# Attention queries and keys as two float32r parts in 64-row tiles, two heads side by side, in place of three bf16 parts

## What was changed

Queries and keys are split into two float32r parts, so that three products of parts (48 rows) take the place of six (96 rows); with the two parts of the row maximum the scores use 50 rows. The two heads of a pair lie in partitions 0 to 63 and 64 to 127, and their matmuls follow each other on the two halves of TensorE's rows. A task of the maxima takes heads of one half of the rows; the first tiles of both query halves share two tasks. One mask matmul serves all heads of a task, with the identity and the mask in float32r. Layer 0's split takes its high part from ScalarE's copy out of PSUM and its low part in one VectorE operation. The row maxima are no longer negated on VectorE (the extra rows of the keys hold -1), and take two operations for the parts where they took four. GpSimd has no part in the splits any more, and its setting of the rows of ones covers the whole keys' arena.

```diff
-Q_PART = [0, 0, 0, 1, 1, 2]
-K_PART = [0, 1, 2, 0, 1, 0]
+Q_PART = [0, 0, 1]
+K_PART = [0, 1, 0]
 TERMS = len(Q_PART)
 M_ROW = TERMS * DK
-KROWS = M_ROW + PARTS
-LOADED = 2 * TERMS * 16
+KROWS = M_ROW + HL
+ROW_TILES = 2
+PAIRS = GROUP // ROW_TILES
+ROWS = P // ROW_TILES
+LOADED = 2 * ROW_TILES * TERMS * 16
...
+    def tasks(kind, half, q, pairs):
+        return [(kind, half, q, i, list(range(p, p + pairs))) for p in range(0, PAIRS, pairs)
+                for i in range(ROW_TILES)]
+
     out = []
     for half in range(QH):
-        tasks = []
+        own = [] if half else tasks("both", QH - 1, 0, PAIRS)
         for q in range(KT):
-            n = min(GROUP, KT // (q + 1))
-            tasks += [("tail", half, q, list(range(h, h + n))) for h in range(0, GROUP, n)]
+            if q:
+                own += tasks("tail", half, q, min(PAIRS, KT // (q + 1)))
             if half:
-                tasks += [("full", half, q, [h]) for h in range(GROUP)]
-        out.append(tasks)
+                own += tasks("full", half, q, 1)
+        out.append(own)
...
-        qs = carve(qs_a, 0, [SLOTS, QH, GROUP, TILE], BF16)
-        ks = carve(ks_a, 0, [SLOTS, GROUP, T], BF16)
+        qs = over("qs", qs_at, [SLOTS, QH, PAIRS, TILE])
+        ks = over("ks", ks_at, [SLOTS, PAIRS, T])
...
                     for t in range(TERMS):
...
+                        for i in range(ROW_TILES):
+                            r = slice(ROWS * i + DK * t, ROWS * i + DK * (t + 1))
+                            sp.dma_start(
+                                qs[r, bass.ds(slot, 1)].bitcast(F32).rearrange("p o a j q -> p (o a j) q"),
+                                qd[L, Q_PART[t], bass.ds(unit, 1), i:QH * GROUP:ROW_TILES]
+                                .rearrange("o a d q -> d (o a) q")
+                            ).then_inc(s["ld"], 16)
...
             def max_task(L, unit, slot, what, bank):
...
-                for j, h in enumerate(heads):
-                    mm = pe.matmul(ps[:, bank, n * j:n * (j + 1)], qs[0:M_ROW, slot, half, h, P * q:P * (q + 1)],
-                                   ks[0:M_ROW, slot, 0 if L else h, at:at + n],
-                                   start=(j == 0), stop=(kind == "full"), skip_group_check=True)
-                if kind == "tail":
-                    for j, h in enumerate(heads):
-                        mm = pe.matmul(ps[:, bank, n * (j + 1) - P:n * (j + 1)], identb[:, :], causal[:, 0, :],
-                                       start=False, stop=True, skip_group_check=True)
+                kind, half, q, i, pairs = what
+                n = TILE if kind == "full" else P * (q + 1)
+                r = slice(ROWS * i, ROWS * i + M_ROW)
+                parts = [(half, j) for j in pairs] if kind != "both" else [(a, j) for a in range(QH) for j in pairs]
+                for k, (a, j) in enumerate(parts):
+                    at = 0 if kind == "full" else a * TILE
+                    mm = pe.matmul(ps[:, bank, n * k:n * (k + 1)], qs[r, slot, a, j, P * q:P * (q + 1)],
+                                   ks[r, slot, 0 if L else j, at:at + n],
+                                   start=(k == 0), stop=(kind == "full"), skip_group_check=True)
+                if kind != "full":
+                    m = len(parts)
+                    mm = pe.matmul(ps[:, bank, 0:n * m].rearrange("p (k n) -> p k n", n=n)[:, :, n - P:n],
+                                   identr[:, :], causal[:, 0:m, :], start=False, stop=True, skip_group_check=True)
...
             def scores(L, unit, slot, k, pair):
...
-                for h in (2 * pair, 2 * pair + 1):
-                    mm = pe.matmul(ps[:, 4 + h, 0:TILE - off], ks[0:KROWS, slot, 0 if L else h, P * j:P * (j + 1)],
-                                   qs[0:KROWS, slot, half, h, off:TILE], start=True, stop=True)
+                for i in range(ROW_TILES):
+                    r = slice(ROWS * i, ROWS * i + KROWS)
+                    mm = pe.matmul(ps[:, 4 + ROW_TILES * pair + i, 0:TILE - off],
+                                   ks[r, slot, 0 if L else pair, P * j:P * (j + 1)],
+                                   qs[r, slot, half, pair, off:TILE], start=True, stop=True)
                 mm.then_inc(s["sx"], 1)
...
             def split(L, n):
...
+                    for u in range(U):
+                        r = slice(0, rows[u])
+                        dve.wait_ge(s["q_hi"], U * n + u + 1)
+                        dve.tensor_tensor(parts[u][r, 1, :].bitcast(F32R), q[r, u, :], parts[u][r, 0, :],
+                                          ALU.subtract).then_inc(s["q_parts"], 1)
                 else:
                     for u in range(U):
                         dve.wait_ge(s["q_ev"], U * n + u + 1)
-                        if n >= 2:
-                            dve.wait_ge(s["q_out"][n % 2][u], OUT[u])
-                        dve.tensor_copy(parts[u][:, 0, :], q[:, u, :]).then_inc(s["q_hi"], 1)
-                for u in range(U + 1):
-                    if u < U:
-                        dve.wait_ge(s["q_rest"], U * n + u + 1)
-                        dve.tensor_copy(parts[u][0:rows[u], 1, :], q[0:rows[u], u, :]).then_inc(s["q_mid"], 1)
-                    if u:
-                        r = slice(0, rows[u - 1])
-                        dve.wait_ge(s["q_mid"], U * n + u)
-                        dve.tensor_tensor(parts[u - 1][r, 2, :], q[r, u - 1, :], parts[u - 1][r, 1, :],
-                                          ALU.subtract).then_inc(s["q_parts"], 1)
+                        dve.scalar_tensor_tensor(out=parts[u][:, 1, :].bitcast(F32R), in0=ps[:, 2 + u, :],
+                                                 scalar=(DK ** -0.5 if u < 2 else 1.0), in1=parts[u][:, 0, :],
+                                                 op0=ALU.mult, op1=ALU.subtract).then_inc(s["q_parts"], 1)
...
+                    half = what[1]
+                    high, low, row = mpart[:, half, 0, :], mpart[:, half, 1, :], ps[0:GROUP * KT, bank, 0:P]
+                    if not (isinstance(unit, int) and unit == 0):
+                        dve.wait_ge(s[f"mr{half}"], ROW_TILES * HL * 16 * unit)
+                    dve.tensor_copy(high.bitcast(F32R), row).then_inc(s["mc"], 1)
+                    dve.wait_ge(s["mc"], NMC * unit + MC[0] * half + half + 1)
+                    dve.tensor_tensor(low.bitcast(F32R), row, high, ALU.subtract).then_inc(s["mx_red"], 1)
...
-            def negate(s, unit, half, reduced):
...
-            def row_part(s, unit, half, j):
...
-                own.step(pool.memset(ks_a[96:P, 0:SLOTS * GROUP * T // 2].bitcast(BF16), 1.0))
+                pool.memset(ks[:, :, :, :].bitcast(F32), -1.0).then_inc(ones_set, 1)
...
-                        pool.tensor_tensor(qf[(n + L) % 2][0:rows, u, :], qf[(n + L) % 2][0:rows, u, :], qp[(n + L) % 2][u][0:rows, 0, :],
-                                           ALU.subtract).then_inc(s["q_rest"], 1)
```

More of the change, by code:

```diff
@@ L106 @@
 TURN_OF_HALF = [i for i, t in enumerate(TASKS) if t[0] == "turn"]
+assert TURN_OF_HALF[0] - max(i for i, t in enumerate(TASKS[:TURN_OF_HALF[0]]) if t[0] == "both" or t[1] == 0) > 3
 PV_LAG = 2
@@ L155, with uses_to_turn @@
 assert (NTASK - 1) % BANKS == 0
-MC = [5, 6]
+MC = [1, 2]
 NMC = sum(MC)
+def uses_to_turn(unit, half):
+    at = {first: [n for uses in bank_uses(first) for n, what in uses if what == TURN_OF_HALF[half]] for first in (0, 1)}
+    assert at[1][0] == at[0][0] - 1
+    return TURN_OF_HALF[half] + 1 if isinstance(unit, int) and unit == 0 else (unit - 1) * USES + NTASK + at[0][0]
 TERN = 12
@@ L322, in adaln_two_layers @@
             names = {}
-            for n in ("p_xn p_tr p_hT q_mm q_ev q_free q_roped q_hi q_rest q_mid q_parts v_mm v_ev qr_sw qr_cos "
+            for n in ("p_xn p_tr p_hT q_mm q_ev q_roped q_hi q_parts v_mm v_ev qr_sw qr_cos "
                       "ld mr0 mr1 mx_mm mx_red mc sx ex dg pv vb ac rcs "
@@ L415, in rows_out @@
                 def rows_out(unit, slot):
                     for half in range(QH):
[L418 to L422, removed]
+                        sp.wait_ge(s["mx_red"], uses_to_turn(unit, half))
@@ new lines, in rows_out @@
+                        for i in range(ROW_TILES):
+                            for part in range(HL):
+                                at = ROWS * i + M_ROW + part
+                                sp.dma_start(qs[at:at + 1, bass.ds(slot, 1), half].bitcast(F32)
+                                             .rearrange("p o j q -> p (o j q)").rearrange("p (a q) -> p a q", q=P),
+                                             mpart[PAIRS * KT * i:PAIRS * KT * (i + 1), half, part, :]
+                                             ).then_inc(s[f"mr{half}"], 16)
@@ L582, in max_task @@
                     half = what[1]
-                    pe.wait_ge(s["mc"], NMC * unit + (1 if half == 0 else MC[0] + 2))
+                    if half:
+                        pe.wait_ge(s["mc"], NMC * unit + MC[0] + 1)
```

(85 more changed lines are left out.)

59 lines of the change are left out of this document (24 added, 35 removed).

## The program it belongs to

```python
q = q / scale
scores = jnp.einsum('bqhd,bkhd->bhqk', q, k)
scores = jnp.where(causal_mask[None, None], scores, NEG)
attn = jax.nn.softmax(scores, axis=-1)
out = jnp.einsum('bhqk,bkhd->bqhd', attn, v).reshape(b, s, HIDDEN)
return out @ w_out
```

## The kernel as it stood

| | before |
|---|---|
| time, median of 3 runs | 1024.14 us (1019.91 to 1025.47) |
| profiled execution, its own time | 1023.01 us |
| its span | 1021.2 us |
| TensorE (PE) matmul busy | 900.2 us, 88% |
| TensorE weight loads (PEld) busy | 484.9 us, 47% |
| VectorE (DVE) busy | 770.3 us, 75% |
| ScalarE (ACT) busy | 466.0 us, 46% |
| GpSimd (POOL) busy | 322.8 us, 32% |
| granted TensorE clock, mean | 0.936 |
| DMA traffic | 48.22 MB |

### Profiler output for the unedited kernel

One profiled execution on the slowest core, in us unless ns is written; L12 is line 12 of the kernel. 1 busy time (PEld: TensorE's weight loads), 2 busy tenths in 40 slices (PEclk: granted clock), 3 DMA queues, 4 the chain that ended last, 5 costly groups with the idle time before them and its releaser, 6 DMA issues. The chain is left out here.

```text
span 1021.2 us, 17819 instructions
## 1 busy us (share of the span) xinstructions
PE 900.2 (88%) x5335; PEld 484.9 (47%) x5340; DVE 770.3 (75%) x1612; ACT 466.0 (46%) x678; POOL 322.8 (32%) x457
## 2 busy tenths in 40 slices
PE   6994999998999987889889659999999999588895
PEld 6652344443444453446456323443444434467775
DVE  6999898886988457563648998888888884567664
ACT  0430366665656634222112304666666666255442
POOL 5145121122221213643724531212122223034355
PEclk9997699999999999999989857999999999899998
DMA  8039624551350051000001442011111000000001
GB/s 294 23 111 162 119 31 56 64 64 34 38 58 2 2 192 60 12 0 1 1 0 39 97 97 40 15 29 40 41 40 33 8 1 2 1 1 0 22 22 41
DMA packets 43601, 48.22 MB, mean 47 GB/s; under 512 B 8081, under 2 KB 37905, under 8 KB 43281
## 3 DMA queue, kind: packets, MB, share of 16 engines
q1 hardware_dynamic: 43536, 47.35, 22.0%
HBM read 34.61 MB, written 12.32 MB: 46 GB/s over the span
## 5 line engine op out<-in xcount | busy, mean ns | idle before, releaser
L1093 DVE TENSOR_REDUCE mraw<-ps 128x1 f32<-128x512 f32 (+3 forms) x608 | 368.6, 653 | 37.8 <-PE ps L595 20.1
L883 ACT ACTIVATE shared<-ps 128x1024 f32<-128x1024 f32 (+3 forms) x384 | 297.2, 811 | 177.6 <-PE ps L606 175.4
L590 PE MATMUL ps<-ks_a,qs_a 96*128 96x512 bf16 (+3 forms) x768 | 232.0, 352 | 35.1 <-DVE mraw L1093 11.3
L1404 POOL TENSOR_SCALAR_AFFINE_SELECT shared<-shared 128x256 f32<-128x256 f32 x256 | 102.7, 407 | 428.0 <-ACT shared L883 424.6
L606 PE MATMUL ps<-qs_a,ks_a 99*128 99x512 bf16 (+3 forms) x768 | 181.5, 330 | 4.4 <-issue 3.1
L590 PEld LDWEIGHTS ps<-ks_a,qs_a 96*128 96x128 bf16 x768 | 71.5, 100 | 195.0 <-DVE mraw L1093 121.3
L624 PE MATMUL ps<-shared,vbuf 128*32 128x512 f32 (+3 forms) x1536 | 163.2, 498 | 0.5 <-POOL shared L1404 0.5
L689 PE MATMUL ps<-hT,qs_a 128*128 128x512 f32 x192 | 92.2, 631 | 12.0 <-DVE shared L1274 11.8
L606 PEld LDWEIGHTS ps<-qs_a,ks_a 99*128 99x128 bf16 x768 | 61.0, 98 | 69.8 <-ACT shared L883 41.1
L595 PE MATMUL ps<-causal,identb 128*128 128x128 bf16 x512 | 92.4, 234 | 0.0
L693 PE MATMUL ps<-hp,gu1r 128*128 128x512 f32 x256 | 64.7, 407 | 15.6 <-DVE qs_a L1326 8.4
(11 more groups left out here) (142 smaller groups left out, 1112.2 us busy)
## 6 DMA issues: line engine op xcount, KB each, us to landing
qs_a<-q_parts SPq DMA_DIRECT2D x96, 128.0 KB, 3.7
ks_a<-k_parts SPq DMA_DIRECT2D x48, 128.0 KB, 5.9
q_parts<-shared SPq DMA_DIRECT2D x16, 192.0 KB, 3.1
q_parts<-attn_a SPq DMA_DIRECT2D x16, 192.0 KB, 3.1
xres<-in_x SPq DMA_DIRECT2D x4, 512.0 KB, 13.1
ks_a<-in_guT SPq DMA_DIRECT2D x1, 2048.0 KB, 11.2
out<-xres SPq DMA_DIRECT2D x4, 512.0 KB, 2.9
attn_a<-in_wmod SPq DMA_DIRECT2D x1, 1536.0 KB, 7.0
```

The lines of the kernel that those rows point to most:

```text
L590: mm = pe.matmul(ps[:, bank, n * j:n * (j + 1)], qs[0:M_ROW, slot, half, h, P * q:P * (q + 1)], ks[0:M_ROW, slot, 0 if L else h, at:at + n ...
L883: act.activation(prob[:, k % RING, 2 * pair:2 * pair + 2, 0:TILE - off], ps[:, 4 + 2 * pair:6 + 2 * pair, 0:TILE - off], ACT.Exp).then_inc ...
L1093: dve.tensor_reduce(mraw[:, int(kind == "tail"), heads[0]:heads[-1] + 1, half * KT + q], ps[:, bank, 0:m * len(heads)].rearrange("p (h k) ...
L1404: pool.affine_select(out=v, in_=v, compare_op=ALU.is_ge, fill=0.0, base=0, pattern=[[0, 2], [1, P]], channel_multiplier=-1).then_inc(s["dg ...
```

## Timing with the edit

Slower: a run takes 26.6% more time than it did.

The changed kernel took 1302.9 us (median of 4 runs, 1288.77 to 1309.6) against 1024.81 us before (4 runs): a ratio of 1.266, 95% interval 1.2523 to 1.2798. It is 278 us slower where 62 us less was forecast. Executions more than 1.5% above the fastest of the same kernel are called slow and are left out of every ratio, while the medians given here hold them; the profiled execution of the changed kernel, 1309.6 us, is one of them.

The account below looks back on a forecast made before the run. TensorE was taken to set the pace in attention, VectorE close behind, and VectorE to limit the projections. 1024 us less 45 (attention) and 17 (projections) gave 962 us, 8 times in 10 between 918 and 1008 us.

Parts of the forecast that it names:

- TensorE sheds 4 us a unit: Attention: two heads side by side on the row halves, and fewer masks, take about 4 us off TensorE's 32 a unit.
- VectorE becomes the limit: Attention: VectorE needs some 26 us a unit and sets the pace; a unit takes about 29 us, saving 45 us.
- lighter splits give 17 us: Projections, limited by VectorE: layer 0 loses two casts, layer 1 one cast per piece; 17 us for both layers together.
- The step that failed: Attention on TensorE: a 512-column float32r matmul lasts as long as a bf16 one, 407 ns against 408.
- a saving, 22 a unit for 32: Attention: masks fall from 32 to 22 a unit, saving some of their 92.4 us.
- the quarter that the prediction counted: Attention: about a quarter of the time of scores and maxima goes, not half, because float32r weight loads take 195 ns.
- The rival named: Attention: heads don't overlap, 128-column float32r matmuls are slower; 1.5 us more a unit, about 1035 us; slower overall given 0.08.
- The work fell as said: VectorE in attention: splitting and negating the row maxima loses eight small operations of about 0.27 us, 2 us a unit.

## Looking back

### Why the prediction was wrong

It had forecast 962 us: TensorE sheds 4 us a unit by running two heads side by side, VectorE becomes the limit at 29 us a unit for 32, and lighter splits give 17 us. (A unit is the attention of four heads of one batch element; there are 16.) The measured time is 1302.9 us. The direction was wrong and the mechanism too.

- **The main cause.** In the change, scores and maxima use half-array matmuls of 48 or 50 rows, and between them stand 352 mask matmuls over the whole array. At each the array switches between two ways of being divided and is drained, and the mask's weight load waits for the matmul under way (102.8 us of idle load time before the masks, 8.2 us in the kernel before); and the granted clock goes from 1.0 to a mean of about 0.6 in attention. With the masks put on the 64 rows of their task's own half alone, which leaves their number and columns as they are and takes away that switch, the kernel took 1023.3 us: 280 us less than the change (1302.9), where the change had lost 278. Such a mask can also run beside matmuls of the other half, but all the masks' own work is worth 42 us at full clock (1043.9 us with 128 rows everywhere, 1001.7 us without the masks as well), so that can't be the 280 us. With all matmuls on 128 rows, no switch and no overlap, the kernel took 1043.9 us at full clock.
- **How it splits.** The drain at the switches costs twice. By itself: in a stretch at full clock, with 64 rows a half, a 512-column maxima matmul with its mask took 0.69 us, against 0.28 us before and 0.29 us in the run with 128 rows, which has the same float32r loads. 22 masks a unit in 16 units make 352 times 0.41, some 144 us if all of it counted; this is an upper estimate, since not every mask follows such a matmul and some drains fall into waits. The rest is the clock: at half clock the same sequence took 1.12 us. The two were not measured apart, because taking the drains away also brings most of the clock back (0.97 in two windows of 50 us, 0.76 in a third).
- **The step that failed.** The prediction took from two rows, 407 ns and 408 ns for 512 columns, that the pass over the scores costs no more in float32r, and put no term in its sum for the clock. The two rows were for 128 and 96 rows of the array, both at or near full clock; they were carried over to matmuls of 48 rows. There the same 512 columns took 673 ns. Rows are not free: the kernel before with only 48 to 51 bf16 rows took 1365.9 us (clock 0.50 between 250 and 300 us, TensorE busy 50.00 of 50), and the change with 66 rows and no switch at the masks took 1279.5 and 1406.4 us (clock 0.50 for most of the attention stages). The second term that was missing is the switch: the prediction saw in the masks only a saving, 22 a unit for 32, and it is at these 22 that the array is drained. So TensorE did not shed 4 us a unit; the unit grew by 18 us, from 30.7 to 48.7.
- **The size of the gain.** Even with the switch gone and most of the clock back the 4 us did not come: with the masks on their own half, attention took 254.5 us in layer 0 and 271.9 us in layer 1 (248 and 243 before), in an execution of 1035.1 us. The 4 us were also not worked out from the quarter that the prediction counted: a quarter of the 413.7 us that scores and maxima are busy is 6.5 us a unit.
- **The rival named.** A slower end was put down to float32r weight loads paid between matmuls, at 1.5 us a unit and 1035 us; 16 units of 1.5 us, less the 17 us of the splits, would make 1031. The direction was right and the size far off. The run with 128 rows, which has no side by side, comes near it in time, 1043.9 us, with weight loads of 192 to 199 ns for scores and maxima where bf16 had 98 to 100. But its attention stages grew by 42 us, 2.6 us a unit, and the rest of the kernel gave 21 us back, so that the nearness is in part luck.
- **Side by side.** It does work: with both heads on the same half the kernel took 1593.7 us, 291 us more, a part of which is a lower clock. But a gain from it counts only where the clock stays and the array isn't drained in between; with the masks on their own half it just pays for the float32r weight loads and for what clock is still missing (1023.3 us, a ratio of 0.9992 to the kernel before).
- **VectorE and the projections.** The work fell as said. The small operations on the row maxima went from 50.6 to 17.7 us in all, 2.1 us a unit, and VectorE's busy time between 75 and 100 us from 23.54 to 14.49 us; the first maxima began at 80.75 us for 90.18. In the change nothing came of it: the maxima's first pass ran mostly at clock 0.50, the first exponential started at 117.0 us for 117.5, and from the last exponential of layer 0 to the first of layer 1 went 262.2 us for 260.2. VectorE never became the limit; its reductions waited 251.5 us for the masks. Where the switches were gone, with the masks on their own half, the 17 us were there: 8.4 us up to the first exponential and 12.5 us between the layers, 21 us together.

The Trainium skill, "TensorE: Matmul & The Clock Gate", in its Part 1 on the HAM clock gate, says that the clock is set by how busy TensorE has been recently. By the profile's busy time that does not hold here: TensorE was busy 50.00 of 50 us at clock 0.50 with 48 bf16 rows and 49.90 of 50 us at 1.0 with 128 rows. The measurement decides: busy time alone doesn't tell which clock is granted, and the rows in use count as well.

Left open: what, beside the rows in use, decides between the two levels, since matmuls of 66 rows ran at 0.50 for 265 to 280 us and then at 1.00, in each layer, and two executions lay 127 us apart; and how far the clock would fall with 48-row matmuls side by side and no switches at all (the value matmuls use all rows of the array in every half-array run).

### What to carry to other kernels

Before fewer contraction rows are counted as free or as a gain, ask what they do to the share of the array in use: a duration read at 96 or 128 rows and full clock isn't that of a 48-row matmul in a stage that then runs at half clock. If matmuls are packed into half-array tiles, pack everything that stands between them too; one small whole-array matmul per task (here an identity, mostly of 128 columns) can cost more than packing brings. Even then packing isn't yet a gain: here it came out even. In the profile, "issue" idle before the weight loads of just those matmuls was the sign of the switches (102.8 us in the change, 3.2 us of idle of any kind in the run with 66 rows). Before other loads it says less: that run has 81.2 us of it before its maxima loads, where no switch stands at the masks. A granted clock of 0.50 beside TensorE busy 50.00 of 50 us was the sign that few rows were in use.

### What the runs showed of the hardware

- The granted clock depends on rows in use and not only on time in use: with one matmul at a time, float32r, it was 1.00 with 128 rows and 0.50 with 66 from 150 to 250 us, TensorE busy 49.8 to 50.0 of 50 us in both. With 66 rows it was 1.00 later in the same trace (400 to 450 us), so few rows allow the low level and don't force it.
- Rows count though they add nothing to the result but a constant a query: going from 48 or 50 to 64 rows a half, the added ones almost all zero in the queries and -1 in the keys, took the time from 1302.9 to 1211.7 us and the span's clock from 0.745 to 0.826.
- Going from half-array to whole-array matmuls makes the next weight load wait for the matmul under way: 0.29 us of idle on average before each mask's load in the change. A matmul of 66 rows doesn't fit a half and has no such wait at the masks (3.2 us before 352 loads).
- Less work can be slower: half of the products left out of the bf16 kernel gave 1365.9 us for 1022.7.
